# One-hot tables ahead of the work on x, in groups of six items with a bank wait at every third

## The chip, the cores and the metric

The kernel runs on one core of a Trainium2 chip. The metric is the device time of one execution in microseconds (us). A core has five engines with instruction queues of their own: TensorE (PE; its weight loads stand in the profile as PEld, its queue's register work as PEldq), VectorE (DVE), ScalarE (ACT), GpSimd (POOL) and SyncE (SP), which here only issues DMAs. They wait for each other on semaphores.

## The reference

A graph network block and a mixture of experts over 3125 nodes of 256 features; `src` and `dst` hold 53125 edges, sorted by `dst`.

```python
def _gin_agg(h, src, dst, eps, n):
    return (1.0 + eps) * h + segment_sum(h[src], dst, n)

def gnn(x):
    h = _gin_agg(x, src, dst, eps1, 3125)
    h = relu(relu(h @ W1a + b1a) @ W1b + b1b)      # 256 -> 512 -> 512
    h = _gin_agg(h, src, dst, eps2, 3125)
    return relu(h @ W2a + b2a) @ W2b + b2b         # 512 -> 512 -> 256
...
x = x + gnn(layernorm(x))
x = x + top2_of_8_experts_ffn(layernorm(x))        # 256 -> 512 -> 256, gelu
```

## The kernel before

The aggregation is a matrix product with a dense count matrix A (3200 by 3200, `a_d` in DRAM), which the kernel builds first. Both aggregations then stream A through a ring of three buffers.

**Edges to items.** The edges are cut into chunks of 128 (CHUNKS = 416), the 3200 target nodes into rows of DT = 16 (ATILES = 200). An item is one chunk's edges that fall into one such row: ITEMS = 416 + 200 - 1 = 615. Items are taken in groups of IG = 7, and TB = 4 groups are one turn of a loop, so there are 22 turns, IGROUPS = 88 groups and IPAD = 616 items. For each item VectorE makes two one-hot tables from `key` and `src_low` (`onehot_group`, L977 to L986: `pick_s`, 128 by 128, and `pick_m`, 128 by 400, both for a whole group in one instruction), and TensorE multiplies them into a PSUM bank (L695), so that the bank collects counts. One row has one of NB = 8 banks; a pair of rows is evacuated to `strip` by ScalarE (L570), which then clears the two banks (L556). Sixteen rows are a strip; SyncE sends it to `a_d` (L359), thirteen in all.

**What a group asks of TensorE's queue (L686 to L696).** It loads IG + 1 registers from `table` in two loads of four (L689): the bank offset of each item and, in the last one, how many bank pairs must have been cleared. It takes the larger of that and 1 (`reg_alu`, L690), waits for `bank_free` (L691), waits for the group's one-hot tables (`onehots`, L692), and then, for each item, forms an address (L694) and issues the product (L695). VectorE may be four groups ahead: it waits at L994 until the items of the group four back are done.

**x.** Ahead of the one-hot tables VectorE takes the statistics of the 25 tiles of x (L969 to L975: `bn_stats`, then `rstd_of`, with a square root on ScalarE, L546). ScalarE clears the first banks only after that root. GpSimd then normalizes each tile (L454), rounds it to the high part (L459) and subtracts that from the normalized tile for the low part (L463); these three run beside the item loop.

**After the loop.** TensorE waits for the last evacuation and for all 25 tiles of x in parts (L745 to L747). SyncE writes the last strip, reads the first groups of A into the ring (`load_group`, L343), VectorE adds 1 + eps on the diagonal (`diag`, L1000), and TensorE starts the first `sums` (L698). Then come the dense products of both layers, and the experts.

Of the kernel before, what the change touches and what calls it, by code (L numbers as in the profile page):

```python
# [5 lines left out]
F32 = mybir.dt.float32  # L6
F32R = mybir.dt.float32r
F16 = mybir.dt.float16
I32 = mybir.dt.int32
U8 = mybir.dt.uint8  # L10
ALU = mybir.AluOpType
ACT = mybir.ActivationFunctionType
# [3 lines left out]
P = 128  # L16
LN_EPS = 1e-5
DT = 16
NB = 8
IG = 7  # L20
TB = 4
SG = 5
BW = 4
# [3 lines left out]
def gnn_moe_kernel(nc, x, src, dst, W1a, b1a, W1b, b1b, W2a, b2a, W2b, b2b, eps1, eps2,  # L27
# [5 lines left out]
    TILES = -(-N // P)  # L33
# [11 lines left out]
    ATILES = NP // DT  # L45
    ITEMS = CHUNKS + ATILES - 1
    IGROUPS = -(-ITEMS // (TB * IG)) * TB
    IPAD = IGROUPS * IG
    MC = TILES * DT

    SW = 2 * P
# [3 lines left out]
    QG = TILES // SG  # L55
# [7 lines left out]
    assert H == 512 and D == 256 and E == 8 and TAIL > 0 and CTAIL > 0 and CFULL == CHUNKS - 1  # L63
    assert TILES == QG * SG and BLKS * BW - TILES == BW - 1 and SLAST == P and MC <= 512
    assert CB == 4 and CLAST == 32 and ITEMS < IPAD and IGROUPS % TB == 0 and IPAD <= 1024
    assert ATILES % 8 == 0 and NB * 512 == 4096 and IG + 1 == 8 and (SW // DT) % 2 == 0

    with ExitStack() as ctx:
        def sb(name, shape, dt=F32):
# [2 lines left out]
        def at(off, name, shape, dt=F32):  # L72

            off = -(-off // 32) * 32
            with ExitStack() as s_:
                if off:
                    s_.enter_context(nc.sbuf_tensor(f"{name}_below", [P, off], U8))
                return s_.enter_context(nc.sbuf_tensor(name, shape, dt))
# [17 lines left out]
        scale = sb("scale", [P, 2])  # L96
# [8 lines left out]
        stats = sb("stats", [P, TILES, 6])  # L105
        mv = sb("mv", [P, TILES, 2])
        ln = sb("ln", [P, 6, TILES])
# [23 lines left out]
        o = 0  # L131
# [12 lines left out]
        o = max(o, TB * IG * (MC + P) * 2)  # L144
# [14 lines left out]
        o = X2 - 18432  # L159
# [10 lines left out]
        o += IPAD * 4  # L170
        assert o <= X2
        o = X2 + 20480
        table = at(o, "table", [P, IGROUPS, IG + 1], I32)
        o += IPAD // IG * (IG + 1) * 4
        ends = at(o, "ends", [P, ATILES // 2], I32)
        o += ATILES * 2
        assert o <= X2 + TILES * D * 4
# [1 line left out]
        row_i = at(RING, "row_i", [P, IPAD], I32)  # L179
# [4 lines left out]
        xp_f = at(XPO, "xp_f", [P, TILES, 2, D])  # L184
# [18 lines left out]
        o = Z3 + 20544  # L203
# [220 lines left out]
        def _(pool):  # L424
# [25 lines left out]
            pool.affine_select(out=before[:, :], in_=ones[:, :], compare_op=ALU.is_gt, fill=0.0,  # L450
                               base=0, pattern=[[1, P]], channel_multiplier=-1).then_inc(consts, 1)

            def norm(t):
                pool.tensor_scalar(xp_f[:, t, 1, :], xp_f[:, t, 1, :], ln[:, 4, t:t + 1], ln[:, 5, t:t + 1],  # L454
                                   ALU.mult, ALU.add).then_inc(xn_made, 1)

            def round_x(t):
                pool.wait_ge(xn_made, t + 1)
                pool.tensor_copy(xp[:, t, 0, :], xp_f[:, t, 1, :]).then_inc(xn_hi, 1)  # L459

            def split_x(t):
                pool.wait_ge(xn_hi, t + 1)
                pool.tensor_tensor(xp[:, t, 1, :], xp_f[:, t, 1, :], xp[:, t, 0, :].bitcast(F32), ALU.subtract).then_inc(xp_made, 1)  # L463


            pool.wait_ge(rstd_made, 1)
            for t in range(TILES + 2):
                if t < TILES:
                    norm(t)
                if 1 <= t <= TILES:  # L470
                    round_x(t - 1)
                if t >= 2:
                    split_x(t - 2)

            for t in range(DIRECT, FULL):
                j = staged_slot(t) % 2
                pool.wait_ge(g_lo, t + 1)
# [56 lines left out]
        def _(act):  # L534
# [7 lines left out]
                              dst[CFULL * P:CFULL * P + 1].rearrange("(p e) -> p e", p=1)).then_inc(edges_in, 16)  # L542
            act.wait_ge(cols_made, 3)
            act.copy(src_low[:, :, :], twice(psum[:, 2048:2048 + IPAD])).then_inc(cols_read, 1)
            act.wait_ge(var_made, 1)
            act.activation(ln[:, 1, :], ln[:, 0, :], ACT.Sqrt).then_inc(root_made, 1)  # L546


            end_of = [act.alloc_register(f"end_of{k}") for k in range(4)]
            end = act.alloc_register("end")  # L550
# [4 lines left out]
            def clear(p):  # L555
                act.copy(pair(p), zero[:, :].rearrange("p (a b) -> p a b", a=1).to_broadcast([P, 2, MC])).then_inc(bank_free, 1)  # L556
# [5 lines left out]
            for p in range(ATILES // 2):  # L562
                if p % 4 == 0:
                    act.load(end_of, ends[0:1, p:p + 4])
                s, c = 2 * p // (SW // DT), 2 * p % (SW // DT)
                if c == 0 and s >= 2:
                    act.wait_ge(strip_put[s - 2], 16)
                act.reg_alu(end, end_of[p % 4], 1, ALU.max)
                act.wait_ge(items_done, act.snap(end, min_val=1, max_val=IPAD))
                act.copy(strip[:, s % 2, :, c * DT:(c + 2) * DT].rearrange("p s (t d) -> p t s d", t=2),  # L570
                         pair(p).rearrange("p t (s d) -> p t s d", d=DT)).then_inc(evac, 1)
                if p + NB // 2 < ATILES // 2:
                    act.wait_ge(evac, p + 1)
                    clear(p)

            def take_sums(b):
                act.wait_ge(ring_used, group_of(0, b, QG))
# [83 lines left out]
        def _(pe):  # L661
# [18 lines left out]
                                       start=(b == 0), stop=(b == CB - 1))  # L680
                mm.then_inc(cols_made, 1)

            reg = [pe.alloc_register(f"item{k}") for k in range(IG + 1)]
            turn = pe.alloc_register("turn")
            pe.wait_ge(tables_made, 2)
            with pe.Fori(0, IGROUPS // TB) as n:  # L686
                for h in range(TB):
                    for k in range(0, IG + 1, 4):
                        pe.load(reg[k:k + 4], table[0:1, ds(n * TB + h, 1), k:k + 4].rearrange("p g k -> p (g k)"))  # L689
                    pe.reg_alu(turn, reg[IG], 1, ALU.max)  # L690
                    pe.wait_ge(bank_free, pe.snap(turn, min_val=1, max_val=ATILES // 2))  # L691
                    pe.wait_ge(onehots, n * TB + (h + 1))  # L692
                    for k in range(IG):
                        off = pe.snap(reg[k], min_val=0, max_val=(NB - 1) * 512)  # L694
                        pe.matmul(psum[:, ds(off, MC)], pick_s[h][:, k, :], pick_m[h][:, k, :], start=False, stop=False,  # L695
                                  skip_group_check=True).then_inc(items_done, 1)  # L696

            def sums(L, b, q):  # L698

                g, w, pieces = group_of(L, b, q), width(b), (xp, gp)[L]  # L700
                F = (KD, KH)[L]
                base = ((b % 2) * KD, (b % 2) * 4)[L]
                pe.wait_ge(ring_in[g % 3], 16 * (g // 3 + 1))
                if diag_of(b, q):
                    pe.wait_ge(diag_made, diag_upto[L, b, q])
                for s in range(q * SG, q * SG + SG):
                    mine = s in tiles_of(b)
                    for k in range(2):
                        for f in range(F):
                            last = s == TILES - 1 and k == 1  # L710
                            to, of = bank[base + f], pieces[:, s, k, f * P:f * P + P]
                            moving = (ring[:, g % 3, :, s % SG, :] if w == BW * P else ring[:, g % 3, 0, s % SG, 0:P])
                            mm = pe.matmul(to[:, 0:w], of, moving, start=(s == 0 and k == 0), stop=last and not mine)  # L713
                            if mine:
                                j = s - b * BW
                                mm = pe.matmul(to[:, j * P:j * P + P], of, diag_lo[:, (L * BLKS + b) % 2, j, :], start=False, stop=last)  # L716
                mm.then_inc(ring_used, 1)
# [25 lines left out]
                    mm.then_inc(down, 1)  # L743

            pe.wait_ge(evac, ATILES // 2)  # L745
            pe.wait_ge(xp_made, TILES)
            pe.wait_ge(weights_in, 16 * NWEIGHTS)  # L747
            for q in range(QG):
                sums(0, 0, q)
            for b in range(BLKS):  # L750
                L, nb = after(0, b)

# [133 lines left out]
        def _(v):  # L886
            made = [0]

            def then(ins):
                made[0] += 1  # L890
                ins.then_inc(dve, 1)
                v.wait_ge(dve, made[0])
# [25 lines left out]
            for b0, b1, n in ((0, CB - 1, P), (CB - 1, CB, CLAST)):  # L918
# [15 lines left out]
            then(v.tensor_copy(row_i[one, :], row_t[one, :]))  # L934
            v.tensor_scalar(table[one, :, 0:IG], row_i[one, :].rearrange("p (g k) -> p g k", k=IG), NB - 1, 9,
                            ALU.bitwise_and, ALU.logical_shift_left)
            last_t = row_i[one, :].rearrange("p (g k) -> p g k", k=IG)[:, :, IG - 1:IG]
            then(v.tensor_scalar(table[one, :, IG:IG + 1], last_t, 1, None, ALU.arith_shift_right))
            v.tensor_scalar(table[one, :, IG:IG + 1], table[one, :, IG:IG + 1], 1, None, ALU.add).then_inc(tables_made, 1)
            then(v.tensor_tensor(row_ends[one, :], psum[one, 3072 + IPAD:3072 + IPAD + ATILES], item_row[one, 0:ATILES], ALU.add))  # L940
            odd = row_ends[one, :].rearrange("p (k t) -> p k t", t=2)[:, :, 1]
            then(v.tensor_scalar(ends[one, :], odd, -1.0, None, ALU.add))
# [23 lines left out]
                then(v.tensor_scalar(quo, quo, 0.5, None, ALU.mult))  # L966
                then(v.reciprocal(rstd, quo))

            v.wait_ge(x_in, 32)  # L969
            for t in range(TILES):  # L970
                ins = v.bn_stats(stats[:, t, :], xp_f[:, t, 1, :])
            then(ins)
            rstd_of(0, TILES, root_made, 1, var_made)
            v.scalar_tensor_tensor(out=ln[:, 5, :], in0=mv[:, :, 0], scalar=-1.0, in1=ln[:, 4, :], op0=ALU.mult,  # L974
                                   op1=ALU.mult).then_inc(rstd_made, 1)  # L975

            def onehot_group(i, h):  # L977

                def tables(to, of, n):
# [12 lines left out]
            with v.Fori(1, IGROUPS // TB) as n:  # L992
                for h in range(TB):
                    v.wait_ge(items_done, n * (TB * IG) + (h - TB + 1) * IG)  # L994
                    onehot_group(n * (TB * IG) + h * IG, h)

            v.wait_ge(weights_in, 16 * NWEIGHTS)
            then(v.tensor_scalar(scale[:, :], scale[:, :], 1.0, None, ALU.add))

            def diag(L, b, q):  # L1000

# [17 lines left out]
                    hi, lo = ((gp[:, t, k, :] for k in range(2)) if n is None else (g_st[:, n % 2, k, :] for k in range(2)))  # L1019
                    v.tensor_tensor(lo, bank[4 + j], hi.bitcast(F32), ALU.subtract).then_inc(g_lo, 1)  # L1020

            for q in range(QG):
                diag(0, 0, q)
            diag(0, 1, 0)
            for b in range(BLKS):
# [202 lines left out]
```

## Time and profile before

| | |
|---|---|
| median of 3 runs | 1303.99 us (1303.37 to 1304.19) |
| profiled execution | 1304.62 us, of which the span of the trace is 1302.8 us |
| TensorE clock granted, mean over the span | 0.933 |
| PE busy | 1122.8 us (86%) |
| PEld busy | 828.1 us (64%) |
| DVE busy | 446.5 us (34%) |
| ACT busy | 331.3 us (25%) |
| POOL busy | 305.3 us (23%) |

Times in the views count from the start of the span. A row gives the line of the kernel, the engine, the operation, what it writes and reads, its shape and its count; an idle time in square brackets names the engine that ended it, and "issue" stands for an idle time that no other engine ended. A clock of 1.00 is the full clock of TensorE, 0.50 half of it.

### The profile page before, as it was taken

What the parts mean: (1) busy time and instruction counts of PE and PEld (TensorE: products, weight loads), DVE (VectorE), ACT (ScalarE), POOL (GpSimd) and SP (SyncE); (2) the same over time, 40 slices, a digit from 0 to 9 for tenths busy, and PEclk for the clock granted to TensorE, in tenths of its full rate; (3) what the DMA queues carried; (4) which work ended last, traced back from release to release, by engine and by line L of the source; (5) the groups of instructions that cost most, each with busy time, mean ns of one, the idle gap of its engine ahead of it and who ended that gap; (6) DMA issues with size and microseconds to landing.
All of it is one profiled execution on the core that took longest, in us unless ns stands there. A gap on an engine that the chain in (4) does not pass through costs nothing.

```text
span 1302.8 us, 17794 instructions
## 1 busy us (share of the span) xinstructions
PE 1122.8 (86%) x5370; PEld 828.1 (64%) x5371; DVE 446.5 (34%) x1080; ACT 331.3 (25%) x619; POOL 305.3 (23%) x227
## 2 busy tenths in 40 slices
PE   2566666649999999999999999999999916999996
PEld 0223322337565565656587888888888815999995
DVE  7999988611010101010103122122212252333331
ACT  1677767601111111111110000000010102344432
POOL 1999940000000000000004020202022031444443
PEclk8788778869999999999999999999999957999999
DMA  7243344366242333512367243534442193344442
GB/s 217 101 189 151 164 201 201 158 236 221 95 147 81 121 110 100 203 67 89 130 274 260 97 154 120 171 97 154 137 128 95 47 327 78 60 76 67 69 69 31
DMA packets 76082, 178.94 MB, mean 137 GB/s; under 512 B 12450, under 2 KB 51307, under 8 KB 74373
## 3 DMA queue, kind: packets, MB, share of 16 engines
q1 hardware_dynamic: 63446, 159.72, 35.0%
q0 software_dynamic: 12144, 18.61, 7.0%
q8 instruction: 29, 0.48, 0.2%
q14 instruction: 16, 0.13, 0.0%
q10 hardware_dynamic: 447, 0.00, 0.0%
HBM read 114.37 MB, written 64.61 MB: 137 GB/s over the span
## 4 chain that ended last, share of the span: by engine, by line
PE 73%; DMA 8%; DVE 8%; issue 5%; ACT 3%; SPq 2%; DVEq 0%; POOL 0%; POOLq 0%; ACTq 0%
PE psum L713 34%; PE psum L732 7%; PE psum L695 6%; PE psum L742 6%; PE psum L850 6%; PE psum L861 5%; DMA out_dram<-yb,dest_i 4%; PE psum L779 3%; PE psum L724 3%; DVE pick_m L980 3%; DMA ring<-a_d 2%; DVE pick_s L980 2%; PE psum L716 1%; ACT strip L570 1%; SPq L397 1%
## 5 line engine op out<-in xcount | busy, mean ns | idle before, releaser
L713 PE MATMUL psum<-ring,gp 128*128 128x512 f32 (+1 forms) x1400 | 325.6, 384 | 3.9 <-ACT aT L579 2.0
L713 PEld LDWEIGHTS psum<-ring,gp 128*128 128x128 f32 x1400 | 247.8, 189 | 51.4 <-issue 2.8
L695 PE MATMUL psum<-pick_m,pick_s 128*128 128x400 f16 x616 | 147.9, 396 | 91.9 <-DVE pick_m L980 31.9
L713 PE MATMUL psum<-ring,xp 128*128 128x512 f32 (+1 forms) x700 | 174.5, 397 | 18.6 <-DVE diag_lo L1011 18.6
L695 PEld LDWEIGHTS psum<-pick_m,pick_s 128*128 128x128 f16 x616 | 67.7, 110 | 171.5 <-issue 150.4
L713 PEld LDWEIGHTS psum<-ring,xp 128*128 128x128 f32 x700 | 125.8, 190 | 52.8 <-issue 29.9
L980 DVE TENSOR_TENSOR pick_m<-key,col_h 128x2800 f16<-128x2800 f16 x88 | 151.9, 1727 | 0.0
L499 POOL DMA_INDIRECT rows_d<-rows,slot_i x50 | 49.4, 989 | 306.4 <-DVE slot_i L1107 292.9
L507 POOL DMA_INDIRECT out_dram<-yb,dest_i x54 | 86.2, 1596 | 141.6 <-DMA out_dram<-yb,dest_i 94.7
L478 POOL DMA_DIRECT2D g_d<-g_st x11 | 6.1, 559 | 468.1 <-DVE g_st L1020 468.0
L850 PEld LDWEIGHTS psum<-xbT,w_now 128*128 128x128 f32 x864 | 106.4, 194 | 4.9 <-ACT xbT L632 2.2
L850 PE MATMUL psum<-xbT,w_now 128*128 128x128 f32 x864 | 107.1, 278 | 1.4 <-DVE w_now L1176 0.9
L1008 DVE SCALAR_TENSOR_TENSOR diag_f<-ident,scale,ring 128x128 f32<-128x128 f32 x50 | 25.2, 504 | 227.2 <-DMA ring<-a_d 226.1
L861 PE MATMUL psum<-we,hbT 128*128 x432 | 102.1, 380 | 0.0
L570 ACT CAST strip<-psum 128x800 fp32r<-128x800 f32 x100 | 82.3, 824 | 63.5 <-PE psum L695 63.0
L742 PE MATMUL psum<-w2a,h2T 128*128 128x512 f32 x200 | 88.2, 594 | 0.5 <-ACT h2T L584 0.5
L454 POOL TENSOR_SCALAR xp_f<-xp_f,ln 128x256 f32<-128x256 f32 x25 | 80.6, 3223 | 28.3 <-DVE ln L974 28.3
L732 PE MATMUL psum<-hT,w1b 128*128 128x512 f32 (+1 forms) x224 | 87.2, 547 | 0.0
L556 ACT COPY psum<-zero 128x800 f32<-128x800 f32 x100 | 82.6, 828 | 3.0
L861 PEld LDWEIGHTS psum<-we,hbT 128*128 128x128 f32 x432 | 77.9, 190 | 8.4
L1020 DVE TENSOR_TENSOR gp<-psum,gp 128x512 fp32r<-128x512 f32 x14 | 9.7, 692 | 193.6 <-ACT gp L591 193.6
L980 DVE TENSOR_TENSOR pick_s<-src_low,col_h 128x896 f16<-128x896 f16 x88 | 63.5, 722 | 16.5 <-PE psum L695 16.5
(176 smaller groups left out, 924.0 us busy)
## 6 DMA issues: line engine op xcount, KB each, us to landing
ring<-a_d SPq DMA_DIRECT2D x60, 1280.0 KB, 5.7
a_d<-strip SPq DMA_DIRECT2D x12, 3200.0 KB, 9.0
we<-in_L_ffn_W_dram SPq DMA_DIRECT2D x2, 4096.0 KB, 23.2
xb<-rows_d SPq DMA_DIRECT2D x54, 128.5 KB, 2.1
g_d<-g_st POOLq DMA_DIRECT2D x11, 512.0 KB, 3.0
ring<-a_d SPq DMA_DIRECT2D x10, 320.0 KB, 3.3
xp_f<-in_x_dram SPq DMA_DIRECT2D x1, 3072.0 KB
xs<-in_x_dram SPq DMA_DIRECT2D x1, 3072.0 KB
```

The lines of the kernel that those rows point to most:

```text
L454: pool.tensor_scalar(xp_f[:, t, 1, :], xp_f[:, t, 1, :], ln[:, 4, t:t + 1], ln[:, 5, t:t + 1], ALU.mult, ALU.add).then_inc(xn_made, 1)
L499: pool.indirect_dma_start(rows_d[:, :], bass.IndirectOffsetOnAxis(slot_i[0:r, c, t:t + 1], 0), rows[0:r, k, j, :], None).then_inc(scattere ...
L507: pool.indirect_dma_start(out[:, :], bass.IndirectOffsetOnAxis(dest_i[:, u:u + 1], 0), yb[:, u, :], None, bounds_check=N - 1, oob_is_err=F ...
L556: act.copy(pair(p), zero[:, :].rearrange("p (a b) -> p a b", a=1).to_broadcast([P, 2, MC])).then_inc(bank_free, 1)
L570: act.copy(strip[:, s % 2, :, c * DT:(c + 2) * DT].rearrange("p s (t d) -> p t s d", t=2), pair(p).rearrange("p t (s d) -> p t s d", d=DT) ...
L695: pe.matmul(psum[:, ds(off, MC)], pick_s[h][:, k, :], pick_m[h][:, k, :], start=False, stop=False, skip_group_check=True).then_inc(items_d ...
L713: mm = pe.matmul(to[:, 0:w], of, moving, start=(s == 0 and k == 0), stop=last and not mine)
L732: mm = pe.matmul(bank[4 + m][:, 0:width(b)], w1b[:, k, m * P:m * P + P], hT[:, k, 0:width(b)], start=(k == 0), stop=(k == KH - 1))
L742: mm = pe.matmul(bank[4 + j], h2T[:, k, j * P:j * P + P], w2a[:, k, :], start=(k == 0), stop=(k == KH - 1))
L850: mm = pe.matmul(bank[u][:, q * P:q * P + P], w_now[u][:, k, q * P:q * P + P], xbT[:, k, :], start=(k == 0), stop=(k == KD - 1))
L861: mm = pe.matmul(bank[5 + u][:, 0:D], hbT[u][:, k, :], we2[:, ds(e, 1), k, :].rearrange("p e n -> p (e n)"), start=(k == 0), stop=(k == KH ...
L980: return v.tensor_tensor(to[h][:, :, :].rearrange("p k (c a) -> p k c a", a=2), of[:, ds(i, IG), :].rearrange("p k (c a) -> p k c a", c=1) ...
```

## The change

The work on x moves behind the item loop. VectorE starts on the one-hot tables at once, and takes the statistics of x when the last table is made. ScalarE does the square root after its last evacuation and then normalizes the 25 tiles in GpSimd's place; VectorE rounds and splits them, twenty tiles ahead of the first `diag` and five behind it. TensorE no longer waits for all 25 tiles, but for five ahead of each of the first five `sums`; GpSimd has no part in x any more.

The groups get six items. With 615 items that is 26 turns of four groups: 104 groups, IPAD = 624. A row of `table` has six offsets and two counts of cleared pairs, and TensorE waits for `bank_free` ahead of the first and of the fourth item of a group, after the wait for the one-hot tables.

```diff
-IG = 7
+IG = 6
...
-        table = at(o, "table", [P, IGROUPS, IG + 1], I32)
+        table = at(o, "table", [P, IGROUPS, IG + 2], I32)
...
-            pool.wait_ge(rstd_made, 1)
-            for t in range(TILES + 2):
-                if t < TILES:
-                    norm(t)
-                if 1 <= t <= TILES:
-                    round_x(t - 1)
-                if t >= 2:
-                    split_x(t - 2)
...
-            act.wait_ge(var_made, 1)
-            act.activation(ln[:, 1, :], ln[:, 0, :], ACT.Sqrt).then_inc(root_made, 1)
...
+            act.wait_ge(var_made, 1)
+            act.activation(ln[:, 1, :], ln[:, 0, :], ACT.Sqrt).then_inc(root_made, 1)
+            act.wait_ge(rstd_made, 1)
+            for t in range(TILES):
+                act.activation(xp_f[:, t, 1, :], xp_f[:, t, 1, :], ACT.Identity,
+                               bias=ln[:, 5, t:t + 1], scale=ln[:, 4, t:t + 1]).then_inc(xn_made, 1)
...
-                    for k in range(0, IG + 1, 4):
+                    for k in range(0, IG + 2, 4):
                         pe.load(reg[k:k + 4], table[0:1, ds(n * TB + h, 1), k:k + 4].rearrange("p g k -> p (g k)"))
-                    pe.reg_alu(turn, reg[IG], 1, ALU.max)
-                    pe.wait_ge(bank_free, pe.snap(turn, min_val=1, max_val=ATILES // 2))
                     pe.wait_ge(onehots, n * TB + (h + 1))
                     for k in range(IG):
+
+                        if k % (IG // 2) == 0:
+                            pe.reg_alu(turn, reg[IG + k // (IG // 2)], 1, ALU.max)
+                            pe.wait_ge(bank_free, pe.snap(turn, min_val=1, max_val=ATILES // 2))
                         off = pe.snap(reg[k], min_val=0, max_val=(NB - 1) * 512)
...
             pe.wait_ge(evac, ATILES // 2)
-            pe.wait_ge(xp_made, TILES)
+            for q in range(QG):
+                pe.wait_ge(xp_made, (q + 1) * SG)
+                sums(0, 0, q)
             pe.wait_ge(weights_in, 16 * NWEIGHTS)
-            for q in range(QG):
-                sums(0, 0, q)
...
+            def parts_of_x(ts):
+
+                for t in range(ts[0], ts[-1] + 2):
+                    if t in ts:
+                        v.wait_ge(xn_made, t + 1)
+                        v.tensor_copy(xp[:, t, 0, :], xp_f[:, t, 1, :]).then_inc(xn_hi, 1)
+                    if t - 1 in ts:
+                        v.wait_ge(xn_hi, t)
+                        v.tensor_tensor(xp[:, t - 1, 1, :], xp_f[:, t - 1, 1, :], xp[:, t - 1, 0, :].bitcast(F32),
+                                        ALU.subtract).then_inc(xp_made, 1)
...
-            for q in range(QG):
+            parts_of_x(range(0, 4 * SG))
+            diag(0, 0, 0)
+            parts_of_x(range(4 * SG, TILES))
+            for q in range(1, QG):
                 diag(0, 0, q)
```

The block of `bn_stats`, `rstd_of` and the multiplication that ends in `rstd_made` moves on VectorE, unchanged, from ahead of `onehot_group` to behind the loop of one-hot tables.

## Rows read from the trace of the kernel before

**Rows 1.** Item-loop stretches: busy us per engine (instructions), PE clock, DMA share, GB/s
```profile
140.00:160.00 20.00, 13.10 (x57) 6.04 (x56) 18.78 (x16) 14.51 (x19) 20.00 (x12) 0.83 0.39 164
200.00:220.00 20.00, 13.27 (x56) 6.10 (x56) 16.59 (x17) 14.63 (x18) 0.00 (x0) 0.83 0.38 164
```

**Rows 2.** Timeline of TensorE, item loop: start us, us, instructions [idle before]
```profile
36.66 5.74 PE L695 MATMUL psum<-pick_m,pick_s 128*128 128x400 f16 x21 [14.53 <-DVE pick_m L980]
...
253.93 1.35 PE L695 MATMUL psum<-pick_m,pick_s 128*128 128x400 f16 x7 [0.76 <-issue]
256.05 1.35 PE L695 MATMUL psum<-pick_m,pick_s 128*128 128x400 f16 x7 [0.77 <-issue]
259.36 2.51 PE L695 MATMUL psum<-pick_m,pick_s 128*128 128x400 f16 x7 [1.95 <-issue]
```

**Rows 3.** Queue of TensorE (PEldq) by line: ns min/median/max, first and last start
```profile
L689 PEldq TENSOR_LOAD <-table x9: 329/332/333, 192.1 to 201.0; - x9
...
L689 PEldq TENSOR_LOAD <-table x4: 910/914/937, 203.1 to 207.5; - x4
...
L690 PEldq FUSED_REGOPS  x88: 72/73/78, 20.7 to 259.0; - x88
...
L692 PEldq ALU_OP  x88: 32/32/42, 34.4 to 259.2; - x88
...
L694 PEldq FUSED_REGOPS  x7: 44/44/50, 197.5 to 198.2; - x7
```

**Rows 4.** Two stretches, with and without a strip on its way to a_d
```profile
202.00:209.00 7.00, 2.87 (x15) 1.49 (x16) 6.26 (x7) 5.04 (x7) 0.00 (x0) 0.89 1.10 468
209.50:219.00 9.50, 8.43 (x34) 3.70 (x32) 7.14 (x8) 7.12 (x9) 0.00 (x0) 0.75 0.00 0
```

**Rows 5.** Chain that ended last, between two groups: start us, us, what
```profile
203.45 0.84 ACT psum L556
204.29 1.24 issue
```

**Rows 6.** Timeline of ScalarE and VectorE ahead of the first one-hot table
```profile
22.17 1.19 ACT L544 CAST src_low<-psum 128x1232 f16<-128x1232 f32 x1 [18.05 <-PE psum L679]
23.38 1.28 ACT L546 ACT_TABLE_LOAD   x1
32.66 0.22 ACT L546 ACTIVATE ln<-ln 128x25 f32<-128x25 f32 x1 [8.01 <-DVE ln L961]
...
23.09 8.26 DVE L971 BATCH_NORM_STATS2 stats<-xp_f 128x6 f32<-128x256 f32 x25
34.37 0.62 DVE L980 TENSOR_TENSOR pick_s<-src_low,col_h 128x896 f16<-128x896 f16 x1
```

**Rows 7.** One-hot tables by line: GpSimd at work (40:177), then not (180:250)
```profile
L980 DVE TENSOR_TENSOR pick_m<-key,col_h 128x2800 f16<-128x2800 f16 x56 | 100.3, 1792 | 0.0
...
L980 DVE TENSOR_TENSOR pick_m<-key,col_h 128x2800 f16<-128x2800 f16 x28 | 45.0, 1607 | 0.0
L980 DVE TENSOR_TENSOR pick_s<-src_low,col_h 128x896 f16<-128x896 f16 x28 | 17.3, 619 | 12.5 <-PE psum L695 12.5
```

**Rows 8.** Timeline between the item loop and the first sums
```profile
260.24 2.49 ACT L570 CAST strip<-psum 128x800 fp32r<-128x800 f32 x3 [2.48 <-PE psum L695]
276.50 0.35 DVE L1008 SCALAR_TENSOR_TENSOR diag_f<-ident,scale,ring 128x128 f32<-128x128 f32 x1 [22.47 <-DMA ring<-a_d]
280.52 0.76 PE L713 MATMUL psum<-ring,xp 128*128 128x512 f32 x1 [18.65 <-DVE diag_lo L1011]
```

**Rows 9.** Groups by line, whole span: rows near the moved operations
```profile
L1010 DVE CAST ring<-diag_f 128x128 fp32r<-128x128 f32 x50 | 11.4, 227 | 1.7
L1176 DVE COPY w_now<-we 128x1024 f32 x54 | 37.9, 702 | 35.0 <-issue 32.7 <-PE psum L850 2.3
L1045 DVE TENSOR_TENSOR xs<-xs,psum 128x256 f32<-128x256 f32 x25 | 9.4, 418 | 78.1 <-PE psum L779 78.1
L632 ACT COPY xbT<-psum 128x256 f32<-128x256 f32 x54 | 20.1, 372 | 126.9 <-PE psum L839 126.9
```

More of the change, by code:

```diff
@@ L65, in gnn_moe_kernel @@
     assert CB == 4 and CLAST == 32 and ITEMS < IPAD and IGROUPS % TB == 0 and IPAD <= 1024
-    assert ATILES % 8 == 0 and NB * 512 == 4096 and IG + 1 == 8 and (SW // DT) % 2 == 0
+    assert ATILES % 8 == 0 and NB * 512 == 4096 and IG + 2 == 8 and IG % 2 == 0 and (SW // DT) % 2 == 0
     with ExitStack() as ctx:
@@ L172, in gnn_moe_kernel @@
         o = X2 + 20480
-        table = at(o, "table", [P, IGROUPS, IG + 1], I32)
-        o += IPAD // IG * (IG + 1) * 4
+        table = at(o, "table", [P, IGROUPS, IG + 2], I32)
+        o += IGROUPS * (IG + 2) * 4
         ends = at(o, "ends", [P, ATILES // 2], I32)
@@ L451, in _ @@
                                base=0, pattern=[[1, P]], channel_multiplier=-1).then_inc(consts, 1)
[L453 to L463, printed above, removed]
-            pool.wait_ge(rstd_made, 1)
-            for t in range(TILES + 2):
-                if t < TILES:
-                    norm(t)
-                if 1 <= t <= TILES:
-                    round_x(t - 1)
-                if t >= 2:
-                    split_x(t - 2)
             for t in range(DIRECT, FULL):
@@ L681, in _ @@
                 mm.then_inc(cols_made, 1)
-            reg = [pe.alloc_register(f"item{k}") for k in range(IG + 1)]
+            reg = [pe.alloc_register(f"item{k}") for k in range(IG + 2)]
             turn = pe.alloc_register("turn")
@@ L936, in _ @@
                             ALU.bitwise_and, ALU.logical_shift_left)
-            last_t = row_i[one, :].rearrange("p (g k) -> p g k", k=IG)[:, :, IG - 1:IG]
-            then(v.tensor_scalar(table[one, :, IG:IG + 1], last_t, 1, None, ALU.arith_shift_right))
-            v.tensor_scalar(table[one, :, IG:IG + 1], table[one, :, IG:IG + 1], 1, None, ALU.add).then_inc(tables_made, 1)
+            last_t = row_i[one, :].rearrange("p (g u k) -> p g u k", u=2, k=IG // 2)[:, :, :, IG // 2 - 1]
+            then(v.tensor_scalar(table[one, :, IG:IG + 2], last_t, 1, None, ALU.arith_shift_right))
+            v.tensor_scalar(table[one, :, IG:IG + 2], table[one, :, IG:IG + 2], 1, None, ALU.add).then_inc(tables_made, 1)
             then(v.tensor_tensor(row_ends[one, :], psum[one, 3072 + IPAD:3072 + IPAD + ATILES], item_row[one, 0:ATILES], ALU.add))
@@ L967, in rstd_of @@
                 then(v.reciprocal(rstd, quo))
[L969 to L975, printed above, removed]
             def onehot_group(i, h):
@@ L995, in _ @@
                     onehot_group(n * (TB * IG) + h * IG, h)
+            v.wait_ge(x_in, 32)
+            for t in range(TILES):
+                ins = v.bn_stats(stats[:, t, :], xp_f[:, t, 1, :])
+            then(ins)
+            rstd_of(0, TILES, root_made, 1, var_made)
+            v.scalar_tensor_tensor(out=ln[:, 5, :], in0=mv[:, :, 0], scalar=-1.0, in1=ln[:, 4, :], op0=ALU.mult,
+                                   op1=ALU.mult).then_inc(rstd_made, 1)
             v.wait_ge(weights_in, 16 * NWEIGHTS)
             then(v.tensor_scalar(scale[:, :], scale[:, :], 1.0, None, ALU.add))
+            def parts_of_x(ts):
[7 more added lines that the diff above has]
+                                        ALU.subtract).then_inc(xp_made, 1)
             def diag(L, b, q):
```

## The prediction

> **What bounds the kernel now.** Start with the timeline of TensorE over the whole span: the item loop is the one long stretch in which TensorE works and yet is not full, and everything behind it waits for its end. Its first product starts at 36.66 us and the first product of its last group, the 88th, at 259.36 [rows 2], 222.7 us for 87 intervals, 2.56 each. All edits but the last part of the work on x touch this stretch or its start, so the question is what sets those 2.56 us.
>
> Three candidates can be read off. VectorE is nearly full in it, but look at the stretches: with GpSimd at work VectorE is busy 18.78 of 20 us and TensorE issues 57 products, with GpSimd silent VectorE is busy 16.59 and TensorE issues 56 [rows 1]. VectorE gained room and the pace stayed. Second, the banks: the chain names ScalarE's clear as what came last in many places. But in the chain the clear that ends at 204.29 is followed by 1.24 us of "issue" ahead of the next product [rows 5]: the bank was free and TensorE still did not start. The third is TensorE's own queue, and its rows decide. Two groups that wait for nobody start 2.12 us apart (253.93 to 256.05), with 1.35 us of products between [rows 2]. In these 2.12 us the queue does two table loads of 0.332, one `reg_alu` of 0.073, a register operation of 0.032 for the waits, and seven addresses, which follow each other at about 0.12 (seven from 197.5 to 198.2) [rows 3]. That is 0.66 + 0.07 + 0.03 + 0.84 = 1.61; what is left, 0.51, is at most 0.085 for each of six gaps and address operations. The queue has no room: it is the bound, and a group has a fixed price of 2.12 - 0.84 = 1.28 us, whatever it holds.
>
> A second thing lies in the same rows. While a strip goes to `a_d` the two loads take 0.914 instead of 0.332 [rows 3], and the group takes 3.31 us (256.05 to 259.36) [rows 2]; the DMAs move 468 GB/s in the one stretch and none in the other [rows 4]. Four such loads lie in one strip's time (x4 in rows 3), 2.3 us; with the twelve strips that are sent inside the loop (the thirteenth goes behind it), 28 us. So the loop is 222.7 = 28 + 87 x 2.238; the 0.12 over 2.12 is mostly the turn's end every fourth group.
>
> **The item loop after.** 615 items in sixes give 104 groups instead of 88. Per group one item goes (-0.12). One `reg_alu` with its wait comes between the third and the fourth item: 0.073 and a gap, from nothing (if the gap is hidden) to 0.085, so 0.07 to 0.16; I take 0.14, since each instruction of this queue shows a gap. No second operation of 0.032 should be needed, because the one there works out the value of the one-hot wait, once per group. Loads stay two. So a group costs 2.238 - 0.12 + 0.14 = 2.258, and 103 intervals cost 232.6. The slow loads hang on the time in which a strip moves, not on the number of groups: again 28 (if they grew with the groups, 33; that bound goes into the range). Sum 260.6, against 222.7: +37.9. The last group runs its products slower, 2.51 for seven [rows 2]; with six it ends 2.51 / 7 = 0.36 sooner.
>
> Neither VectorE nor ScalarE gets in the way of this: the one-hot pair of seven lasts 1.607 + 0.619 us without GpSimd [rows 7]; the two shapes differ by 1904 columns and 0.988 us, 0.519 ns each, so a pair of six lasts 2.226 - 528 x 0.519 / 1000 = 1.95, under 2.258 even if nothing overlaps. Nothing is queued behind TensorE's new wait but its own next items, and the clear in rows 5 ended 1.24 us ahead of the group that it preceded; I cost its waiting at nothing. If ScalarE were late, the price would be the rest of its clear, up to 0.84 each time.
>
> **The start.** The first table no longer waits for statistics and root. It starts at 34.37 now; VectorE is free at 23.09 [rows 6], but ScalarE's `src_low` lands only at 22.17 + 1.19 = 23.36. That gains 34.37 - 23.4 = 11.0; the shorter tables gain 0.27 (528 x 0.519 ns), and the `reg_alu`, now behind the one-hot wait, costs 0.14. ScalarE's first clears, which waited for the root at 32.66, follow `src_low` and are no later than the table. Together -11.1.
>
> **Behind the loop.** Before, 280.52 - 261.87 = 18.65 us pass between the last product and the first `sums` [rows 2, 8]: the last evacuation, the last strip, the first ring load (VectorE gets it at 276.50, 14.6 after the last product), four diagonals in 4.02. The moved work has to fit into that. VectorE makes the last tables when the group four back is done, so it is free some 4 x 2.25 + 2 x 1.2 + 0.8 (the last group's slower products) - 1.9 = 10.3 us ahead of the last product's end. Statistics up to the root take 32.66 - 23.09 = 9.6, so they are done 0.7 ahead of it. ScalarE is later: it evacuates until 262.73 (260.24 + 2.49, 0.86 behind the last product) [rows 8], loads a table (1.28 [rows 6]) and takes the root at +2.1. From root to the end of `rstd` pass 34.37 - 32.66 = 1.7: +3.9. A normalized tile takes ScalarE about 0.4, by the copy of the same shape (0.372 [rows 9]); the first is there at +4.3.
>
> VectorE then has twenty tiles ahead of the diagonals. Splitting is like the addition of 128 by 256, 0.418; rounding lies between the casts of 128 and of 1024 columns, 0.227 and 0.702, and comes to 0.227 + 128 x 0.475 / 896 = 0.295 [rows 9]. End to end that is 0.71 a tile. But operations overlap: 25 `bn_stats` of this shape take 8.26, 0.33 each [rows 6], so 0.33 and 0.21, 0.54 a tile. Twenty tiles end at 4.3 + 10.8 = 15.1 or 4.3 + 14.3 = 18.6, and with 4.02 for the diagonals `sums` start at 19.1 to 22.6 instead of 18.65: +0.5 to +3.9. I take +1.0, near the overlapping end, which has the row of the same shape. The cover is the strip and ring transfers; without it all 19 us would show. The last five tiles have the time of four `sums` and cost nothing. GpSimd's old work was off the path (it is silent at 200:220 [rows 1], 60 us ahead of `sums`), so its removal gives nothing by itself; SyncE's queue keeps its order.
>
> **Sum.** +37.9 - 0.4 - 11.1 + 1.0 = +27.4. On the profiled execution's 1304.6 that is 1332.0; the median of the runs lies 0.6 lower.
>
> **The rivals.**
>
> *The period shrinks with the items (faster).* If a group's time goes with what it holds, 2.238 x 6/7 = 1.918, the loop is 103 x 1.918 + 28 = 225.6 (+2.9), and with -10.5 for all else (-0.4 - 11.1 + 1.0) the time is 1297. It decides where a group is under (222.7 + 10.5 - 28) / 103 = 1.99 us. For it: waits and queue work lie on top of each other, and some of the fixed part may hide behind products. Against it: 0.76 us of TensorE's idle time per group ends by no one else's work [rows 2].
>
> *VectorE is the bound, and is freed of GpSimd (faster).* A loop of 103 tables at 1.95 is 201, -21.8; with -10.5 it gives 1272. For it: `pick_m` takes 1.792 with GpSimd and 1.607 without [rows 7]. Against it: the pace that did not change [rows 1]. The Trainium skill, "SBUF — State Buffer", section "Who interferes with whom", states this mechanism: a VectorE instruction with two SBUF inputs contends with a GpSimd instruction that reads SBUF, and the later one blocks. The trace agrees that the tables are slower then, by 0.185 us on average.
>
> *The long groups are bank waits, and the half-group waits remove them (same).* Then the 28 us go: 232.6 instead of 222.7, and with -10.5 the time is 1304. For it: such groups follow an evacuation that fills a strip. Against it: the loads themselves are the longer ones [rows 3]. The Trainium skill, same page, section "SBUF: two separate sides", speaks for it: DMA and engines cannot slow each other in SBUF. Here the rows differ from it, 0.914 against 0.332 us for the same load.
>
> *The second wait needs an operation of its own.* 0.032 and a gap, 0.10 a group, +10: 1342.
>
> *The operation of 0.032 folds into the new order.* The bank wait then rides on the address: -0.10 a group, 1322.
>
> **How the numbers follow.** Forecast (1325 to 1338: slow loads by groups +5, tiles of x +3, the wait's price -7 to +2) 0.66; second operation 0.12; folded 0.10; period by items 0.06; VectorE 0.03; bank waits 0.03. A measurement of this kernel can tell about 0.2% from no change. Slower 0.88, same 0.03, faster 0.09. The range from 1320 to 1343 leaves out the last three.
>
> **What the profile will show.** The first product near 25.6 us; 624 products, group starts 2.1 to 2.2 us apart in calm stretches and 3.3 beside a strip; L689 x208 with the same two durations; VectorE waiting for TensorE in most groups; the last product near 288 us; the first `sums` 19 to 21 us later; from there the old course. Wrong would be: calm groups under 2.0, or `sums` held by x for more than 4 us.

## The result and the profile after

The changed kernel takes 1329.87 us (median of 4 runs, 1329.53 to 1330.13) against 1304.09 us (1303.37 to 1305.2) beside it: ratio 1.0196, interval 1.0183 to 1.0209, 25.8 us slower, where the forecast was 1332. From its page, the span and the busy times:

```profile
span 1327.8 us, 18114 instructions
...
PE 1136.5 (86%) x5378; PEld 828.4 (62%) x5379; DVE 450.0 (34%) x1162; ACT 345.1 (26%) x644; POOL 160.8 (12%) x152
```

Between the two profiled executions the 25.0 us of span divide as follows; the stretches are those of the prediction.

| stretch | before | after | difference | predicted |
|---|---|---|---|---|
| start to first item product | 36.66 | 27.83 | -8.8 | -11.1 |
| first product to first product of the last group | 222.69 | 258.76 | +36.1 | +37.9 |
| products of the last group | 2.51 | 2.18 | -0.3 | -0.4 |
| last product to first `sums` | 18.65 | 19.68 | +1.0 | +1.0 |
| first `sums` to the end | 1022.2 | 1019.4 | -2.9 | 0 |

**The start.** The timeline around the first table (start, duration, what, in brackets the idle time ahead of it) answers to [rows 6]:

```profile
21.75 2.59 PE L661 MATMUL psum<-in_c,edge_l 128*128 128x512 f16 x8
27.83 3.77 PE L679 MATMUL psum<-pick_m,pick_s 128*128 128x400 f16 x12 [3.50 <-DVE pick_m L956]
...
24.37 1.20 ACT L522 CAST src_low<-psum 128x1248 f16<-128x1248 f32 x1 [20.25 <-PE psum L661]
...
25.67 0.56 DVE L956 TENSOR_TENSOR pick_s<-src_low,col_h 128x768 f16<-128x768 f16 x1 [1.33 <-ACT src_low L522]
```

VectorE waits 1.33 us for `src_low`, as the prediction had it, but `src_low` itself starts at 24.37 instead of 22.17.

**The loop.** The timeline of TensorE answers to [rows 2]:

```profile
257.37 1.19 PE L679 MATMUL psum<-pick_m,pick_s 128*128 128x400 f16 x6 [1.36 <-ACT psum L531]
260.68 2.18 PE L679 MATMUL psum<-pick_m,pick_s 128*128 128x400 f16 x6 [2.12 <-DVE pick_m L956]
...
270.81 1.20 PE L679 MATMUL psum<-pick_m,pick_s 128*128 128x400 f16 x6 [0.42 <-DVE pick_m L956]
272.96 1.19 PE L679 MATMUL psum<-pick_m,pick_s 128*128 128x400 f16 x6 [0.95 <-DVE pick_m L956]
275.10 1.19 PE L679 MATMUL psum<-pick_m,pick_s 128*128 128x400 f16 x6 [0.95 <-DVE pick_m L956]
...
286.59 2.18 PE L679 MATMUL psum<-pick_m,pick_s 128*128 128x400 f16 x6 [0.18 <-issue]
```

Calm groups of six start 2.14 to 2.15 us apart, no less than the 2.12 of calm groups of seven, and 3.31 beside a strip (257.37 to 260.68). There are 104 of them instead of 88. The brackets name `pick_m`, but what they name was long done. The tables by line, from 180 to 250 us (busy us, mean ns, then idle time and what ended it), show it:

```profile
L956 DVE TENSOR_TENSOR pick_m<-key,col_h 128x2400 f16<-128x2400 f16 x28 | 39.3, 1402 | 0.0
L956 DVE TENSOR_TENSOR pick_s<-src_low,col_h 128x768 f16<-128x768 f16 x28 | 15.6, 558 | 20.8 <-PE psum L679 20.5
```

VectorE stood idle for 20.8 of 70 us, for TensorE; its last table ended at 278.33 (276.93 + 1.40, below), 8.26 us before the group that uses it (286.59). Behind the first four groups, every table of the loop was ready at least 2.2 us before its group started, 6.2 in the median. The queue of TensorE by line answers to [rows 3]: the loads in a stretch without and one with a strip, then the new register operation, the old one of 0.032, and the addresses (ns min/median/max).

```profile
L671 PEldq TENSOR_LOAD <-table x5: 327/330/333, 270.1 to 274.4; - x5
...
L671 PEldq TENSOR_LOAD <-table x6: 334/914/948, 256.1 to 262.7; - x6
...
L676 PEldq FUSED_REGOPS  x208: 72/74/83, 27.6 to 286.9; - x104
...
L672 PEldq ALU_OP  x104: 32/32/42, 21.4 to 286.3; - x104
...
L678 PEldq FUSED_REGOPS  x18: 44/44/50, 270.7 to 275.8; - x18
```

208 loads instead of 176 and 208 `reg_alu` instead of 88; the operation of 0.032 stays one per group. The windows answer to [rows 4] (busy us per engine, granted clock, DMA share, GB/s): the slow loads lie where the strip of 256.38 is on its way.

```profile
256.00:266.00 10.00, 5.36 (x19) 2.20 (x18) 5.63 (x6) 4.92 (x7) 0.00 (x0) 0.68 0.77 328
267.00:276.00 9.00, 6.36 (x28) 2.78 (x26) 8.47 (x9) 6.80 (x9) 0.00 (x0) 0.84 0.00 1
```

**Behind the loop.** The timeline answers to [rows 8]:

```profile
276.93 1.40 DVE L956 TENSOR_TENSOR pick_m<-key,col_h 128x2400 f16<-128x2400 f16 x1
278.24 5.97 DVE L976 BATCH_NORM_STATS2 stats<-xp_f 128x6 f32<-128x256 f32 x18
...
288.80 0.82 ACT L545 CAST strip<-psum 128x800 fp32r<-128x800 f32 x1 [3.19 <-PE psum L679]
...
290.94 0.22 ACT L552 ACTIVATE ln<-ln 128x25 f32<-128x25 f32 x1
...
292.76 12.40 ACT L555 ACTIVATE xp_f<-xp_f,ln 128x256 f32<-128x256 f32 x25 [1.60 <-DVE ln L979]
...
303.75 0.77 DVE L993 TENSOR_TENSOR xp<-xp_f,xp 128x256 fp32r<-128x256 f32 x2
...
308.45 0.76 PE L697 MATMUL psum<-ring,xp 128*128 128x512 f32 x1 [19.68 <-DVE diag_lo L1007]
```

The last table ends 10.4 us ahead of the last product (288.77), the root comes 2.2 behind it, 20 tiles are split by 304.5, and the diagonals end 3.9 later.

### The profile page after: what moved, and what is told of

It is laid out like the page before. It is cut to its first block, busy times and chain, and to the rows that moved or that the text cites. A ratio compares the mean times of both kernels' runs of the same rounds, so it can differ in the third digit from the quotient of the medians.

```text
span 1327.8 us, 18114 instructions
## 1 busy us (share of the span) xinstructions
PE 1136.5 (86%) x5378; PEld 828.4 (62%) x5379; DVE 450.0 (34%) x1162; ACT 345.1 (26%) x644; POOL 160.8 (12%) x152
## 4 chain that ended last, share of the span: by engine, by line
PE 74%; DMA 7%; DVE 7%; issue 5%; ACT 4%; SPq 2%; DVEq 0%; POOL 0%; POOLq 0%; ACTq 0%
PE psum L697 33%; PE psum L679 8%; PE psum L716 6%; PE psum L726 5%; PE psum L834 5%; PE psum L845 5%; DMA out_dram<-yb,dest_i 4%; PE psum L763 3%; PE psum L708 3%; DVE pick_m L956 3%; ACT strip L545 2%; ACT psum L531 2%; PE psum L700 1%; SPq L397 1%; DMA ring<-a_d 1%
## 5 line engine op out<-in xcount | busy, mean ns | idle before, releaser
L679 PE MATMUL psum<-pick_m,pick_s 128*128 128x400 f16 x624 | 161.4, 409 | 103.0 <-DVE pick_m L956 47.9
L956 DVE TENSOR_TENSOR pick_m<-key,col_h 128x2400 f16<-128x2400 f16 x104 | 145.9, 1402 | 0.0
L956 DVE TENSOR_TENSOR pick_s<-src_low,col_h 128x768 f16<-128x768 f16 x104 | 57.9, 557 | 61.2 <-PE psum L679 59.2
L624 ACT ACTIVATE hbT<-psum,b_c 128x128 f32<-128x128 f32 x216 | 61.6, 368 | 26.2 <-issue 24.5
```

The source lines that it names most:

```text
L624: act.activation(hbT[u][:, k, :], bank[u][:, k * P:k * P + P], ACT.Gelu, bias=b1_c[:, ds(e, 1), k:k + 1].rearrange("p e k -> p (e k)")).th ...
L956: return v.tensor_tensor(to[h][:, :, :].rearrange("p k (c a) -> p k c a", a=2), of[:, ds(i, IG), :].rearrange("p k (c a) -> p k c a", c=1) ...
```

## The experiments

The theory is the prediction's: a group has a price in TensorE's own queue (two loads, register operations and their gaps), whatever it holds, and the loads are slow while a strip is on its way. The rivals were VectorE freed from GpSimd, and waits for banks that the second wait shortens. After the first runs a third question came up: what makes the loads slow.

**x_alone** is the changed kernel with the groups as before:

```diff
-IG = 6
+IG = 7
```

with the table row and the single wait of before. 

> The work on x behind the tables as in the change, but groups of seven with one bank wait, as before. Theory (TensorE's queue sets the loop): the loop keeps its length, 222 to 223 us from the first to the last group start, although GpSimd is silent; the start gains 9 to 11, the part behind the loop costs 1 to 2: 1294 to 1297 us. Rival (VectorE bound, freed of GpSimd): the loop shrinks by about 18 or more, under 1280 us.

Measured: 1295.88 us, ratio 0.9912 (0.9881 to 0.9943). The first product is at 27.25, 9.4 earlier; the loop takes 221.96, as before (222.69), though GpSimd is silent throughout. The stretches of [rows 1]:

```profile
140.00:160.00 20.00, 11.64 (x50) 5.33 (x49) 16.85 (x16) 14.36 (x18) 0.00 (x0) 0.83 0.43 185
200.00:220.00 20.00, 12.72 (x56) 5.95 (x55) 15.32 (x16) 14.12 (x18) 0.00 (x0) 0.84 0.38 164
```

VectorE has 3 to 5 us of each 20 free and the pace is the old one. VectorE does not set it: the rival falls.

**groups_alone** is the kernel before with the groups of six, their table and their two waits, and the work on x where it was. 

> The work on x as before (GpSimd, ahead of the tables), groups of six with two bank waits. Theory: the loop grows by 36 us as in the change, start and end stay: about 1339 to 1341 us. Rival (a group's time goes with its items): 1304 to 1308 us. Rival (VectorE bound): it would lie clearly above 1341, since VectorE is not freed here and makes more tables.

Measured: 1338.3 us, ratio 1.0237 (1.0208 to 1.0266). The loop takes 259.22, as in the changed kernel (258.76). In spans the two parts give -9.3 (1293.5) and +34.0 (1336.8), together +24.7 against +25.0 for both: they add up.

**one_wait** takes the changed kernel and waits once per group, for the later count:

```diff
-                        if k % (IG // 2) == 0:
-                            pe.reg_alu(turn, reg[IG + k // (IG // 2)], 1, ALU.max)
+                        if k == 0:
+                            pe.reg_alu(turn, reg[IG + 1], 1, ALU.max)
```

> The changed kernel with one register operation and one bank wait per group, for the last item's bank, ahead of the first item; groups of six as in the change. Theory: 0.13 us less in each of 104 groups, 13 to 14 us: about 1316 us. Rival (bank waits matter and the half-group waits relieve them): no faster than the changed kernel, 1330 us or more.

Measured: 1319.13 us, ratio to before 1.0103 (1.0068 to 1.0137); the loop 247.16, 11.6 less than in the changed kernel, 0.113 per interval, although its table loads beside the strips cost 2 us more (30.6 against 28.7, each load counted beyond 0.333). Two calm groups in TensorE's timeline:

```profile
259.26 1.19 PE L679 MATMUL psum<-pick_m,pick_s 128*128 128x400 f16 x6 [0.83 <-DVE pick_m L956]
261.26 1.19 PE L679 MATMUL psum<-pick_m,pick_s 128*128 128x400 f16 x6 [0.81 <-DVE pick_m L956]
```

They are 2.00 apart instead of 2.14. The second wait saves nothing; it and its register operation cost 0.13 to 0.14 a group. The bank-wait rival falls.

**packed** has x as in x_alone and packs two table entries into a word, so that one load of four registers does; each item then unpacks its own:

```diff
-                    for k in range(0, IG + 1, 4):
-                        pe.load(reg[k:k + 4], table[...])
+                    pe.load(reg[0:4], words[...])
...
+                        if k % 2:
+                            pe.reg_alu(offs, reg[k // 2], 12, ALU.logical_shift_right)
+                        else:
+                            pe.reg_alu(offs, reg[k // 2], 4095, ALU.bitwise_and)
```

> As x_alone, but two table entries share one 32-bit word, so that a group loads its registers with one load instead of two and takes them apart with register operations. Theory: the queue loses about 0.45 us of 2.12 per group (one load of 0.33 with its address operation and gaps, less the unpacking), until VectorE's tables at 2.06 per group become the bound: loop 183 to 195 us, 1257 to 1268 us in all. The slow loads beside a strip halve, which this includes. Rival (bank or table waits set the loop): the time of x_alone, 1294 to 1297 us.

Measured: 1296.94 us, ratio 0.9922 (0.9893 to 0.9951). The expectation of the theory is missed: the time is that of x_alone. The queue's rows say why:

```profile
L673 PEldq TENSOR_LOAD <-words x88: 328/334/939, 21.9 to 253.5; - x88
...
L680 PEldq FUSED_REGOPS  x264: 124/133/139, 28.8 to 255.9; - x132
...
L682 PEldq ALU_OP  x352: 32/32/36, 28.6 to 256.1; - x176
```

The loads are halved, but the address of an odd item (264 of them) now takes 0.133 instead of 0.044, and an even item has an operation of 0.032 more, with a gap. Calm groups of its timeline start 2.28 to 2.36 apart, where x_alone has 2.12: unpacking costs more in the same queue than the load gave. The loads beside the strips cost 12.5 us less (15.7 against 28.2 in x_alone), so the loop is only 4.2 longer (226.19), and a shorter stretch behind it brings the time to that of x_alone. By its time alone this run would have spoken for the rival, so the load was tried in another way.

**load8** has x as in x_alone and loads eight registers at once:

```diff
-                    for k in range(0, IG + 1, 4):
-                        pe.load(reg[k:k + 4], table[0:1, ds(n * TB + h, 1), k:k + 4]...)
+                    for k in range(0, IG + 1, 8):
+                        pe.load(reg[k:k + 8], table[0:1, ds(n * TB + h, 1), k:k + 8]...)
```

> x_alone (groups of seven, one bank wait) with its eight table entries loaded by one instruction instead of two of four. It adds no unpacking. Theory (TensorE's queue sets the loop): an address operation and two gaps go (0.17 us), and of the second load of 0.33 us an unknown part, so 0.17 to 0.50 us of 2.12 per group: loop 179 to 207 us instead of 222, with VectorE's 2.06 per group (181 us) as the floor; 1258 to 1280 us in all. Rival (bank or table waits, or products, set the loop): the time of x_alone, 1294 to 1297 us.

Measured: 1276.02 us, ratio 0.9776 (0.9753 to 0.9798), the fastest kernel here. Its loads by line, and three calm groups in TensorE's timeline:

```profile
L671 PEldq TENSOR_LOAD <-table x88: 587/592/1823, 20.1 to 230.1; - x88
```

```profile
190.21 1.36 PE L677 MATMUL psum<-pick_m,pick_s 128*128 128x400 f16 x7 [0.42 <-issue]
192.09 1.36 PE L677 MATMUL psum<-pick_m,pick_s 128*128 128x400 f16 x7 [0.53 <-issue]
193.98 1.36 PE L677 MATMUL psum<-pick_m,pick_s 128*128 128x400 f16 x7 [0.53 <-issue]
```

One load of 0.592 stands for two of 0.332, which is 0.07 less; the second load's own address operation (0.052) and the gaps of both (some 0.11, what is left) go with it. The group goes from 2.12 to 1.88. Nothing but the queue was touched.

**load8_half** is load8 with the table in 16-bit entries. 

> As load8, with the table in 16-bit entries, so that one load reads 16 bytes, as many as one of the two loads did. Theory: the load costs 0.33 us, 0.50 us of 2.12 per group go, the slow loads beside a strip halve, and the queue at about 1.6 us falls under VectorE's 2.06 per group, which becomes the bound: loop 181 to 192 us, 1254 to 1265 us in all, and TensorE's idle time ends by VectorE's tables. Rival (waits or products set the loop): 1294 to 1297 us.

Measured: 1414.63 us, ratio 1.0841 (1.0815 to 1.0867). The sign was missed. Its loads, and two groups in the timeline:

```profile
L673 PEldq TENSOR_LOAD <-table_h x88: 1917/1922/6797, 20.7 to 363.5; - x88
```

```profile
204.38 2.51 PE L679 MATMUL psum<-pick_m,pick_s 128*128 128x400 f16 x7 [0.70 <-issue]
207.60 2.51 PE L679 MATMUL psum<-pick_m,pick_s 128*128 128x400 f16 x7 [0.71 <-ACT psum L533]
```

Eight entries of 16 bits take 1.922 us to load. The load is 1.33 longer than in load8, and the group 1.33 to 1.34 longer (3.22 against 1.88 to 1.89): the clearest evidence that the loop follows the queue.

**six_load8** is the changed kernel with the one load of eight. 

> The changed kernel with one table load of eight registers in place of two of four. If the queue of TensorE sets the pace, the calm period falls by what it fell with groups of seven (2.12 to 1.88, 0.24 us): 104 groups x 0.24 = 25 us, about 1305 (1301 to 1309), and the price of the smaller groups against the same kernel with sevens (1276) stays near 29 us. If a pair of one-hot tables (0.55 + 1.40 us, with overlap 1.79 from one to the next in the changed kernel) or the bank waits take over, the period stays at 2.0 or more and the time is 1315 or more.

Measured: 1305.51 us (10 runs, 1305.07 to 1307.09), ratio 1.0008 (0.9996 to 1.002): level with the kernel before, 24.4 us under the changed one. Two calm groups in the timeline, 1.88 apart:

```profile
250.91 1.19 PE L679 MATMUL psum<-pick_m,pick_s 128*128 128x400 f16 x6 [0.69 <-DVE pick_m L956]
252.79 1.19 PE L679 MATMUL psum<-pick_m,pick_s 128*128 128x400 f16 x6 [0.69 <-DVE pick_m L956]
```

The cheaper load thus hides the price of the smaller groups without removing it: against load8 the span is 29.4 us longer (1303.4 and 1274.0).

**twice** sends each of the first eleven strips a second time, in the changed kernel; **twice_upper** sends only partitions 64 to 127 again (TensorE's table is read from partition 0):

```diff
+                if s < STRIPS - 2:
+                    sp.dma_start(spare_d[s, 0:P, :, 0:w], strip[0:P, s % 2, :, 0:w].bitcast(F32)).then_inc(strip_put[s], 16)
```

and with `64:P` in place of `0:P` for twice_upper. twice: 

> The changed kernel; each of the first eleven strips is sent a second time, to a spare tensor, right behind the first; its buffer is refilled only when both are out. Theory (the loads are slow while a strip is on its way): twice the time with slow loads, so 2.3 us more for each of eleven strips, 25 us: loop about 284, 1355 us. Rival (the long groups come from the evacuation that fills a strip, or from bank waits): no more than 2 us longer than the changed kernel.

twice_upper: 

> As twice, but only the upper 64 partitions of a strip are sent again; the table that TensorE's queue reads lies in partition 0. If any DMA out of this memory makes the loads slow, half the bytes take half the time and the loop grows by about half of what twice adds, 12 us: 1342 us. If only a DMA that reads partition 0, or its neighbours, does, the loop stays at 259 and the time at 1330 us.

Measured: twice 1360.85 us, ratio 1.0437 (1.0408 to 1.0465); twice_upper 1364.68, ratio 1.0455 (1.0433 to 1.0478). Counting loads over 1.4 times the median, 50 were slow in the changed kernel, 102 in twice and 96 in twice_upper; beyond 0.333 each, the table loads cost 28.7, 59.3 and 62.9 us in all. The loops, 289.41 and 292.99, are 30.7 and 34.2 longer than that of the changed kernel (25 was expected of twice), just what the loads take more (30.6 and 34.2). So a strip's way out makes the loads slow, and twelve ways out cost the 28 us that the prediction took. twice_upper meets neither of the two times that were expected of it, 1342 and 1330: the bytes are not what counts, nor the table's partition, and the half send takes as long as the whole one. The DMA issues of twice_upper (KB each, median us to landing):

```profile
a_d<-strip SPq DMA_DIRECT2D x10, 3200.0 KB, 9.3
spare_d<-strip SPq DMA_DIRECT2D x10, 1600.0 KB, 16.5
```

The second send, issued right behind the first, lands after 16.5 us with half the bytes, as with all of them (16.3). One pair goes out from 166.7 on; the first send has landed by 176.0, the second by 183.6. The loads in between:

```profile
L674 PEldq TENSOR_LOAD <-table x5: 333/1087/1107, 176.2 to 183.0; - x5
```

Three of the five take 1.09 to 1.11 us while nothing but partitions 64 to 127 is read.

**copy_dram** and **copy_in** move as many bytes beside the loop, but not out of the on-chip memory: from `a_d` to a second place in DRAM, and from `a_d` into memory that the loop does not use.

```diff
+                    sp.wait_ge(strip_put[s], 16)
+                    sp.dma_start(spare_d[s, :, :, 0:w], a_d[s, :, :, 0:w]).then_inc(strip_put[s], 16)
```

with `xp_f[:, :, 0, 0:w]` as the target in copy_in. copy_dram: 

> The changed kernel, in which each of the first eleven strips, once it is in a_d, is copied from there to a second place in DRAM: as many more bytes moved by the same queue as in the kernel that sends each strip twice, none of them out of the on-chip memory. If a table load is slow only while a DMA reads or writes the on-chip memory, the slow loads stay near 50 and the time near 1330 (1326 to 1334). If any DMA traffic of this core does it, the slow loads go to about 100 and the time to 1355 to 1366, as in the kernel that sends each strip twice.

copy_in: 

> The changed kernel, in which each of the first eleven strips, once it is in a_d, is read back from there into a part of the on-chip memory that is not used during the item loop. If any DMA that touches the on-chip memory makes table loads slow, the slow loads go to about 100 and the time to 1350 to 1366. If only a DMA that reads out of this memory does, the slow loads stay near 50 and the time near 1330 (1326 to 1335).

Measured: 1329.3 us, ratio 1.0184 (1.0164 to 1.0203), and 1332.54, ratio 1.0206 (1.0187 to 1.0224): the time of the changed kernel, with 50 and 51 slow loads. The loads while a strip goes out and then while its copy runs, first in copy_dram, then in copy_in, and last in twice, where the first row covers both sends and the second the pause behind them:

```profile
L675 PEldq TENSOR_LOAD <-table x6: 331/908/928, 172.1 to 180.8; - x6
...
L675 PEldq TENSOR_LOAD <-table x10: 330/333/335, 182.9 to 192.4; - x10
```

```profile
L676 PEldq TENSOR_LOAD <-table x6: 334/915/955, 172.7 to 181.4; - x6
...
L676 PEldq TENSOR_LOAD <-table x11: 327/332/340, 181.9 to 193.0; - x11
```

```profile
L674 PEldq TENSOR_LOAD <-table x9: 887/950/981, 166.1 to 179.9; - x9
...
L674 PEldq TENSOR_LOAD <-table x6: 331/333/335, 183.0 to 187.9; - x6
```

Ten and eleven loads beside a copy of 3200 KB stay at 0.333 and 0.332. Of the DMAs tried, only those that read out of the on-chip memory make a table load slow.

## Why the prediction came out as it did

**The sum, +27.4 against +25.0.** The total is nearer than its terms. The start gained 2.3 less than forecast; against that, the loop lost 1.8 less and the rest of the span came out 2.9 shorter with no term for it. That these cancel is luck.

**The bound.** The queue of TensorE sets the loop: load8 and load8_half changed the load alone, and the group followed, in the second to 0.01 us. That VectorE and the banks do not set it is shown by x_alone and one_wait.

**The loop, +37.9 against +36.1.** The slow loads cost 28.7 us by time (28 predicted), 50 of them before and after, though there are 16 groups more; the bound "if they grew with the groups" is out. The rest, 258.76 - 28.7 = 230.1, is 2.234 for each of 103 intervals against 2.258. With the slow loads taken off in the same way, x_alone has (221.96 - 28.2) / 87 = 2.227 for a group of seven and one_wait (247.16 - 30.6) / 103 = 2.103 for a group of six with one wait. If the order of the two waits costs nothing, the item that goes is worth 0.125 (0.12 predicted), the `reg_alu` with its wait 0.131 (0.14), and 0.011 lies in the base: the sum took 2.238 from the kernel before, whose loop is 0.7 longer than that of x_alone. The three make the 0.024. No second operation of 0.032 appears, so that rival is out; nor does the group come under 1.99, where the faster rival would have begun.

**The start, -11.1 against -8.8.** This step failed, in its sentence "`src_low` lands only at 22.17 + 1.19 = 23.36". It lands at 25.57 and carries the first table with it: 34.37 - 25.67 = 8.7. Of the 2.2 us, 0.6 are there already when TensorE first works (9.92 before, 10.50 after); 1.6 come from two blocks of eight setup products, which took 2.08 and 1.53 us in the profile of before and 2.59 each here. In the profiles of the eleven experiments the second block takes 2.56 to 2.59 each time, and the third 2.56 to 2.59 in ten and 2.08 in copy_dram; groups_alone, whose start is that of before, has 2.59 for both. So the profile of before was the exception, which no edit explains. The granted clock is 1.00 in the windows of both, so what made those products faster there stays open. The order it predicted (ScalarE, not VectorE, comes last) holds.

**Behind the loop, +1.0 and +1.0.** VectorE is free 10.4 us ahead of the last product (10.3 predicted), the root starts at +2.2 (+2.1), `rstd` at +3.95 (+3.9). A normalized tile takes 0.50 us, where the copy gave 0.4, and the cast and the subtraction 0.29 and 0.42 (0.295 and 0.418); tiles follow each other every 0.54, as forecast from the overlap of `bn_stats`. The agreement in the total is in part luck. The sum at its overlapping end gave +0.5, with twenty tiles done at +15.1, and the forecast of +1.0 was a choice above it; the tiles were done at +15.8. And the cover moved: the ring's first load lands 13.9 us behind the last product (14.5 before), and the first diagonal starts at +15.7 (+14.6 before), so x holds `sums` for 1.7 us. With ScalarE at 0.50 and VectorE at 0.54 per tile, the new order has little left: a ScalarE slower by a tenth would set the pace (estimated from these two).

**The rest, 0 against -2.9.** The prediction had no term here. From first `sums` to the end the profiles of the eleven experiments lie between 1018.0 and 1023.6, and their order does not follow any edit (x_alone 1022.3, groups_alone 1020.0, six_load8 1018.0, copy_in 1023.6). The -2.9 is within that, but no run tells what of it is chance.

**The rivals.** "The period shrinks with the items" is refuted by 2.14 against 2.12. "VectorE is the bound, and is freed of GpSimd" had its mechanism: the Trainium skill, "SBUF — State Buffer", section "Who interferes with whom", says that a VectorE instruction with two SBUF inputs contends with a GpSimd instruction that reads SBUF, and the trace agrees (1.792 us for `pick_m` beside GpSimd [rows 7], VectorE 18.78 of 20 us busy there [rows 1] and 16.85 in x_alone). It only did not lie on the path. "The long groups are bank waits": the loads are the longer ones, and they remain. The same page of the Trainium skill, section "SBUF: two separate sides", says that DMA and engines cannot slow each other in SBUF. If a load of queue registers goes by an engine's port, twice would by it cost nothing; which port it takes, no run shows. The measurement decides: 0.950 against 0.333 us for the same load, and 31 us for the kernel. Beside a DMA that writes, the rows of copy_in show no such slowing (0.332).

## What to carry to other kernels

When no engine is full, read the queue of the engine that issues the work: a loop whose groups wait for nobody and still do not start has its price in loads and register operations, and fewer, larger groups with one wide load (0.59 us for eight registers) beat more groups with finer waits. A "released by" in a timeline is to be held against the end of the instruction that it names, here 8 us earlier. A sum of parts that each rest on one row of one execution should carry the spread of the row, above all for setup work that runs once.

## What the runs showed of the hardware

Loading registers of TensorE's queue from on-chip memory takes 0.33 us for four 32-bit words, 0.59 for eight, but 1.92 for eight 16-bit entries. The load becomes 0.91 to 0.95 for four words while a DMA reads out of that memory (1.09 to 1.11 while only other partitions are read, in twice_upper), and stays at 0.33 beside a DMA that writes into it or runs between two places in DRAM. Issued right behind a send of 3200 KB, a send of 64 partitions took as long to land as one of 128 (16.5 and 16.3 us). A `reg_alu` with its wait costs a group 0.13 to 0.14 us, though its row shows 0.073.
